# Six idle matrix products behind the sixth expansion of the queries, and the engines' queues in a new order behind the opening

**Profile.** The page is one execution under the profiler, slowest core; times in us unless marked ns, Lnnn a source line. Parts: engine busy times, 40 slices in busy tenths (PEclk is TensorE's granted clock), DMA queues, the critical chain, the costliest instruction groups (busy, mean ns, idle before and its releaser), DMA issues.

```text
span 273.8 us, 6465 instructions; the slowest of 8 cores (268.8 to 273.8 us)
## 1 busy us (share of the span) xinstructions
PE 255.6 (93%) x2451; PEld 219.7 (80%) x2451; DVE 187.2 (68%) x476; ACT 158.2 (58%) x311; POOL 79.5 (29%) x86
## 2 busy tenths in 40 slices
PE   7598799999998999999999999989999999999992
PEld 5477588899987899888887787668888876999992
DVE  3368988898877658896999876367988514146125
ACT  2140237575645354869424779878244899998520
POOL 6293452252432644217932322030000001201001
PEclk9779799999999999999999999999999999999999
DMA  5799799000000000025210001043501000000000
GB/s 101 158 279 305 157 302 288 3 4 0 1 2 2 0 0 2 0 92 183 78 40 19 0 2 22 2 135 94 159 2 23 2 19 2 2 0 22 3 0 19
DMA packets 15118, 17.29 MB, mean 63 GB/s; under 512 B 2080, under 2 KB 10672, under 8 KB 15088
## 3 DMA queue, kind: packets, MB, share of 16 engines
q1 hardware_dynamic: 14288, 16.50, 21.9%
q10 hardware_dynamic: 800, 0.39, 0.6%
HBM read 14.00 MB, written 2.36 MB: 60 GB/s over the span
## 4 chain that ended last, share of the span: by engine, by line
PE 66%; DVE 17%; DMA 5%; issue 4%; ACT 4%; SPq 1%; ACTq 1%; POOL 0%; DVEq 0%; POOLq 0%
PE up_bank L1110 8%; PE down_bank L1135 8%; PE value_bank L1135 8%; DVE most L1367 7%; PE score L953 7%; PE value_bank L1020 4%; DMA wv<-in_L_attn_Wv 3%; PE small L885 3%; PE score L940 3%; PE score L1068 2%; ACT probs L612 2%; PE value_bank L1013 2%; DVE hT L1448 2%; PE score L994 2%; PE score L1054 2%
## 5 line engine op out<-in xcount | busy, mean ns | idle before, releaser
L612 ACT ACTIVATE probs<-score 128x1024 f32<-128x1024 f32 x48 | 47.9, 1025 | 22.7 <-PE score L994 18.1
L1367 DVE TENSOR_REDUCE most<-score 128x4 f32<-128x1024 f32 x32 | 38.1, 1221 | 3.7 <-PE score L1054 2.0
L739 POOL TENSOR_TENSOR rstd<-ve,half 128x2 f32<-128x2 f32 x12 | 8.9, 746 | 107.6 <-DVE ve L1267 107.5
L587 ACT ACTIVATE half_up<-up_bank,half_b 128x256 f32<-128x256 f32 x64 | 26.8, 472 | 20.1 <-PE up_bank L1110 13.7
L1110 PE MATMUL up_bank<-hidT,w 128*128 128x256 f32 x128 | 34.1, 389 | 0.9 <-ACT half_up L587 0.8
L1135 PE MATMUL value_bank<-w,hT 128*128 128x128 f32 x256 | 33.2, 277 | 0.0
L1135 PE MATMUL down_bank<-w,hT 128*128 128x128 f32 x256 | 33.1, 277 | 0.0
L1135 PEld LDWEIGHTS value_bank<-w,hT 128*128 128x128 f32 x256 | 30.9, 192 | 1.2
L1135 PEld LDWEIGHTS down_bank<-w,hT 128*128 128x128 f32 x256 | 30.7, 191 | 1.3 <-issue 0.4
L775 POOL TENSOR_TENSOR shift<-nm,const 16x512 fp32r<-16x512 f32 x16 | 18.3, 1142 | 44.5 <-DVE nm L1340 44.3
L1110 PEld LDWEIGHTS up_bank<-hidT,w 128*128 128x128 f32 x128 | 21.9, 190 | 5.0 <-ACT half_up L587 1.7
(11 more groups left out here) (187 smaller groups left out, 497.8 us busy)
## 6 DMA issues: line engine op xcount, KB each, us to landing
w<-in_L_ffn_w SPq DMA_DIRECT2D x2, 1024.0 KB, 12.7
w<-in_L_ffn_We SPq DMA_DIRECT2D x2, 1024.0 KB, 12.1
by_head<-halves SPq DMA_DIRECT2D x8, 256.0 KB, 2.6
ks<-by_head SPq DMA_DIRECT2D x12, 128.0 KB, 2.9
qs<-by_head SPq DMA_DIRECT2D x12, 128.0 KB, 3.1
qs<-mostT SPq DMA_DIRECT2D x4, 128.0 KB, 2.7
rows<-in_rows SPq DMA_DIRECT2D x1, 448.0 KB, 6.4
rows<-in_rows SPq DMA_DIRECT2D x1, 320.0 KB, 6.6
```

What stands on the lines that cost most here:

```text
L587: last = act.activation(half_up[:, i % 2, ft % 2, :], src, ACT.Identity, scale=0.5, bias=half_b1[:, at])
L612: act.activation(probs[:, x % KEPT, :], src[:, :], ACT.Exp, scale=SCALE).then_inc(probs_ready.sem, 1)
L1367: v.tensor_reduce(most[:, att % 2, :, PAIR * jp:PAIR * jp + PAIR, g].rearrange("p t e -> p e t"), score_of(("most", m)).rearrange("p (e t ...
```

**Starting point.**

| | before |
|---|---|
| median of three runs | 273.56 us (273.35 to 274.66) |
| the profiled execution's own time | 275.59 us |
| its span on the slowest core (core 2) | 273.8 us |
| busy on that core: TensorE, VectorE, ScalarE, GpSimd | 255.6, 187.2, 158.2, 79.5 us |

**Reference program.**

```python
x = L0_attn_hidden_states                      # (16, 256, 128)
xn = _layernorm(x)
x = x + _L0_attn_ref(xn, ...) + _L0_ffn_ref(xn, ...)
xn = _layernorm(x)
x = x + _L1_attn_ref(xn, ...) + _L1_ffn_ref(xn, ...)

def _L0_attn_ref(...):                         # 16 heads of 8, relative positions
    attn = einsum('bhld,bhrd->bhlr', q, k) * scale
    rel = einsum('bhld,lrd->bhlr', q, dist_emb[clip(r - l, -64, 8) + 64]) * scale
    attn = softmax(attn + rel)
    return einsum('bhlr,bhrd->bhld', attn, v) ... @ Wo.T + bo

def _L0_ffn_ref(...):                          # eight experts, the best two count
    h = silu(einsum('td,edf->tef', flat, w1) + b1)
    y = einsum('tef,efd->ted', h, w2) + b2
    out = einsum('te,ted->td', combine, y)

def _L1_attn_ref(...):                         # 16 heads of 8 over 256 keys
def _L1_ffn_ref(...):                          # attention, then eight experts with exact gelu
    out1 = _layernorm(x + attn_out, ln1_g, ln1_b)
    acc = acc + o * gate                       # for each expert
    return _layernorm(out1 + acc, ln2_g, ln2_b)
```

**Change tried.** Behind the sixth expansion of the queries (spread.5) stands a new piece fill.6: six products of 128x128 by 128x512, written to the bank value_bank, ahead of turn_max.1. The branch that chooses a fill's bank is changed for it; no list of before had an entry that took the old branch. From the part behind the opening on, the lists of TensorE, ScalarE, VectorE and GpSimd hold the same pieces in another order. On GpSimd, place.0 (clears the table of placed values) stands ahead of shift.4 and no longer behind shift.9, clear.2 ahead of mask.5, and split.7 behind clear.5. At the end, the products b2.3 and with them the addition add_b2.3 stand behind the last expert's down.63 and add.31.

```diff
--- before.py
+++ after.py
...
-        mix.0 fill.2 scores.0 scores.1 spread.4 scores.2 scores.3 turn_max.0 spread.5 turn_max.1 spread.6 subtract.0
-        subtract.1 spread.7 scores.4 scores.5 turn_x.1 scores.6 scores.7 turn_hid.0 values.0 k.2 turn_max.2 up.0
-        turn_values.0 up.1 subtract.2 logits.0 up.2 turn_max.3 scores.8 v.1 up.3 subtract.3 scores.9 up.4 turn_n1.1
-        values.1 scores.10 mix.1 up.5 scores.11 turn_max.4 q.2 down.0 down.1 subtract.4 down.2 up.6 scores.12 up.7
-        turn_hid.1 scores.13 down.3 turn_max.5 q.3 up.8 down.4 down.5 down.6 spread.8 subtract.5 turn_max.6 down.7
-        spread.9 up.9 subtract.6 scores.14 turn_values.1 spread.10 scores.15 up.10 spread.11 down.8 down.9 spread.12
-        scores.16 turn_max.7 scores.17 k.3 up.11 subtract.7 turn_max.8 values.2 scores.18 scores.19 turn_values.2
-        values.3 up.12 turn_values.3 subtract.8 spread.13 down.10 turn_max.9 turn_ao.0 scores.20 scores.21 down.11
...
+        mix.0 fill.2 scores.0 scores.1 spread.4 scores.2 scores.3 turn_max.0 spread.5 fill.6 turn_max.1 spread.6
+        subtract.0 subtract.1 spread.7 scores.4 scores.5 turn_x.1 scores.6 scores.7 turn_hid.0 values.0 k.2 turn_max.2
+        up.0 turn_values.0 up.1 subtract.2 logits.0 up.2 turn_max.3 scores.8 v.1 up.3 subtract.3 scores.9 up.4
+        turn_n1.1 values.1 scores.10 mix.1 up.5 turn_max.4 scores.11 q.2 down.0 subtract.4 up.6 down.1 down.2 up.7
+        scores.12 turn_hid.1 scores.13 q.3 turn_max.5 down.3 up.8 down.4 down.5 subtract.5 spread.8 down.6 turn_max.6
+        down.7 turn_values.1 spread.9 up.9 subtract.6 scores.14 spread.10 scores.15 up.10 spread.11 down.8 down.9
+        scores.16 turn_max.7 spread.12 scores.17 up.11 k.3 subtract.7 values.2 turn_max.8 up.12 scores.18 scores.19
...
-        score.31 turn_values.21 values.22 turn_hid.3 up.44 up.45 turn_values.22 up.46 up.47 logits.3 values.23 up.48
-        up.49 down.44 down.45 up.50 up.51 up.52 down.46 down.47 turn_values.23 up.53 up.54 down.48 up.55 down.49
-        down.50 down.51 up.56 turn_gates.3 down.52 down.53 b2.3 down.54 up.57 up.58 up.59 up.60 down.55 up.61 up.62
-        down.56 down.57 up.63 down.58 down.59 down.60 down.61 down.62 down.63 turn_ao.5 o.5
+        score.31 values.22 turn_hid.3 turn_values.21 up.44 up.45 logits.3 values.23 up.46 up.47 turn_values.22 up.48
+        up.49 down.44 down.45 up.50 up.51 down.46 up.52 down.47 turn_values.23 up.53 up.54 down.48 down.49 up.55
+        down.50 up.56 down.51 up.57 turn_gates.3 up.58 up.59 down.52 turn_ao.5 down.53 up.60 down.54 down.55 down.56
+        up.61 up.62 down.57 up.63 down.58 down.59 down.60 down.61 down.62 down.63 b2.3 o.5
...
-        compare.0 choose.0 add_mix.1 minus_max.4 partial_max.10 var_x1.1 silu.3 q_low.2 silu.4 partial_max.11
-        norm_x1.1 add.0 partial_max.12 silu.5 partial_max.13 add.1 minus_max.5 silu.6 silu.7 q_low.3 add.2
-        mask_spread.8 minus_max.6 add.3 mask_spread.9 silu.8 mask_spread.10 divide.1 silu.9 partial_max.14
-        mask_spread.11 partial_max.15 add.4 mask_spread.12 minus_max.7 partial_max.16 partial_max.17 minus_max.8
-        k_low.3 silu.10 divide.2 silu.11 partial_max.18 partial_max.19 divide.3 mask_spread.13 minus_max.9
-        partial_max.20 partial_max.21 mask_spread.14 minus_max.10 add.5 mask_spread.15 silu.12 partial_max.22
-        partial_max.23 silu.13 minus_max.11 add_o.0 partial_max.24 partial_max.25 silu.14 add.6 silu.15 add_b2.0
...
+        compare.0 choose.0 add_mix.1 minus_max.4 silu.3 silu.4 var_x1.1 q_low.2 norm_x1.1 silu.5 partial_max.10 add.0
+        partial_max.11 partial_max.12 partial_max.13 minus_max.5 q_low.3 add.1 silu.6 silu.7 add.2 mask_spread.8
+        minus_max.6 silu.8 divide.1 mask_spread.9 add.3 mask_spread.10 silu.9 partial_max.14 mask_spread.11
+        partial_max.15 add.4 minus_max.7 mask_spread.12 partial_max.16 silu.10 partial_max.17 k_low.3 minus_max.8
+        partial_max.18 silu.11 partial_max.19 silu.12 divide.2 minus_max.9 mask_spread.13 divide.3 partial_max.20
+        partial_max.21 mask_spread.14 minus_max.10 mask_spread.15 add.5 partial_max.22 add_o.0 silu.13 partial_max.23
+        minus_max.11 partial_max.24 partial_max.25 add_b2.0 add.6 silu.14 silu.15 partial_max.26 partial_max.27
+        minus_max.12 silu.16 add.7 minus_max.13 var_x.2 take_logits.1 silu.17 norm_x.2 bias1.2 divide.4 router.1
...
-        var_acc.2 centre_acc.2 add.24 norm_acc.2 add.25 add.26 add.27 add.28 add.29 add.30 add_b2.3 add.31 var_acc.3
-        centre_acc.3 add_o.5 norm_acc.3
+        divide.22 router.3 compare.3 add.22 add.23 divide.23 var_acc.2 choose.3 add.24 centre_acc.2 norm_acc.2 add.25
+        add.26 add.27 add.28 add.29 add.30 add.31 add_b2.3 var_acc.3 centre_acc.3 add_o.5 norm_acc.3
...
     "gpsimd": """
         root.0 copy_wk.0 root.1 far.0 spread_copy.0 mask.0 gain_n1.0 mask.1 half_b1.0 root.2 mask.2 shift.0 shift.1
-        root.3 root.4 mask.3 shift.2 shift.3 gain_n1.1 shift.4 root.5 mask.4 shift.5 shift.6 mask.5 shift.7 shift.8
-        mask.6 shift.9 place.0 shift.10 shift.11 mask.7 clear.2 shift.12 shift.13 root.6 shift.14 shift.15 split.0
-        split.1 clear.3 split.2 split.3 split.4 split.5 split.6 split.7 root.7 clear.4 root.8 gain_hid.2 clear.5
+        root.3 root.4 mask.3 shift.2 shift.3 gain_n1.1 place.0 shift.4 root.5 shift.5 shift.6 mask.4 shift.7 clear.2
+        mask.5 shift.8 shift.9 mask.6 shift.10 shift.11 mask.7 shift.12 shift.13 root.6 split.0 shift.14 shift.15
+        split.1 split.2 split.3 clear.3 split.4 split.5 split.6 root.7 clear.4 root.8 gain_hid.2 clear.5 split.7
         root.9 gain_hid.3 root.10 root.11
     """,
 }
@@ -1144,9 +1143,9 @@
                 if what == "fill":
                     if ("scores", 3) not in begun:
                         fill(i, score[1][:, 512:1024])
-                    elif ("up", 0) not in begun:
-                        pe.wait_ge(k_split.sem, k_split.at(0, 2))
-                        fill(i, up_bank[:, :])
+                    elif ("values", 0) not in begun:
+                        pe.wait_ge(q_split.sem, q_split.at(0, 2))
+                        fill(i, value_bank[:, :])
                     else:
                         free_down_bank()
                         for _ in range(i):
```

More of the change, by code:

```diff
@@ L94 @@
-        turn_hid.1 scores.13 down.3 turn_max.5 q.3 up.8 down.4 down.5 down.6 spread.8 subtract.5 turn_max.6 down.7
-        spread.9 up.9 subtract.6 scores.14 turn_values.1 spread.10 scores.15 up.10 spread.11 down.8 down.9 spread.12
-        scores.16 turn_max.7 scores.17 k.3 up.11 subtract.7 turn_max.8 values.2 scores.18 scores.19 turn_values.2
-        values.3 up.12 turn_values.3 subtract.8 spread.13 down.10 turn_max.9 turn_ao.0 scores.20 scores.21 down.11
-        spread.14 subtract.9 turn_max.10 up.13 spread.15 scores.22 subtract.10 scores.23 scores.24 o.0 turn_max.11
@@ new lines @@
+        scores.16 turn_max.7 spread.12 scores.17 up.11 k.3 subtract.7 values.2 turn_max.8 up.12 scores.18 scores.19
+        values.3 subtract.8 spread.13 turn_values.2 down.10 turn_max.9 scores.20 turn_values.3 scores.21 turn_ao.0
+        down.11 spread.14 subtract.9 turn_max.10 up.13 spread.15 scores.22 subtract.10 o.0 scores.23 scores.24
+        scores.25 turn_max.11 turn_gates.0 up.14 down.12 subtract.11 up.15 down.13 b2.0 up.16 scores.26 scores.27
+        down.14 turn_max.12 down.15 turn_max.13 up.17 subtract.12 logits.1 values.4 up.18 subtract.13 turn_values.4
@@ new lines @@
+        scores.28 values.5 scores.29 turn_x.2 up.19 qk.2 scores.30 turn_max.14 up.20 scores.31 qk.3 up.21 subtract.14
+        turn_max.15 values.6 up.22 v.2 turn_values.5 subtract.15 up.23 v.3 turn_values.6 most.0 most.1 values.7
+        down.16 down.17 up.24 down.18 most.2 most.3 down.19 up.25 turn_gates.1 most.4 most.5 down.20 down.21 down.22
+        most.6 most.7 down.23 up.26 down.24 most.8 most.9 up.27 turn_most.2 down.25 b2.1 most.10 up.28 fill.1
+        turn_values.7 most.11 score.0 up.29 down.26 most.12 most.13 up.30 down.27 score.1 most.14 up.31 values.8
@@ new lines @@
+        most.15 score.2 down.28 turn_ao.1 down.29 o.1 down.30 turn_most.3 score.3 score.4 down.31 fill.2 turn_values.8
+        score.5 values.9 score.6 score.7 values.10 turn_values.9 turn_x.3 score.8 score.9 v.4 turn_values.10 values.11
+        score.10 score.11 turn_values.11 values.12 score.12 turn_ao.2 score.13 turn_values.12 score.14 o.2 values.13
+        qk.4 score.15 values.14 turn_hid.2 turn_values.13 turn_values.14 logits.2 values.15 up.32 fill.4 v.5 up.33
+        fill.5 qk.5 turn_values.15 most.16 most.17 up.34 down.32 most.18 down.33 up.35 most.19 most.20 turn_ao.3 up.36
@@ L114 @@
+        down.34 most.21 most.22 up.37 o.3 down.35 most.23 most.24 turn_gates.2 up.38 down.36 most.25 up.39 b2.2
+        most.26 most.27 up.40 down.37 down.38 up.41 most.28 most.29 down.39 up.42 turn_most.4 most.30 most.31 down.40
+        up.43 down.41 score.16 score.17 down.42 down.43 score.18 turn_most.5 score.19 values.16 score.20 score.21
```

(53 more changed lines are left out.)

**Effect.** New time over old: 1.0201, so slower.

| | before | after |
|---|---|---|
| median | 273.79 us (273.35 to 274.66, four runs) | 279.40 us (277.84 to 281.43, four runs) |
| ratio to before, 95% interval | | 1.0201 [1.0144, 1.0259] |
| spans of the eight cores, median | 270.2 us | 274.0 us |
| slowest core of the profiled execution | 273.8 us | 277.9 us |

The changed kernel is 2.0% slower. Some executions, whatever the kernel, show a lower clock on one die or both and take some per cent longer; times, medians and mean clocks are of the others alone. The profiled execution of before is a long one (275.6 us against the median of 273.8 us), so the last row makes the loss on the slowest core look smaller than the first.

The account below looks back on a forecast made before the run. TensorE, busy 93% of the span, was taken to bound the kernel. 273.6 - 1.2 (clock) - 0.5 (reshuffle) + 0.5 (tail) = 272.4 us, 8 times in 10 between 270.6 and 274.3 us.

Parts of the forecast that it names:

- The clock behind the idle products: Behind the sixth expansion: six idle products fit into TensorE's 1.78 us gap, keep the clock up and gain 1.2 us.
- The reshuffle: New order of the engines' lists behind the opening: gains 0.5 us, as TensorE's queue is already dense.
- the tail: End of the kernel: the b2 addition, now between the last expert's addition and the variance, costs about 0.5 us.
- GpSimd's moves: Value table's clearing moves ahead into idle time, last expert's split behind later work; both off the path, no time counted.
- Its sentence for the other side: Whole kernel: VectorE absorbs the clock gain, TensorE's dense stretch gets 1 us of waits, tail adds 0.5: 275.0 us; slower 0.14.

**Why the prediction was wrong.**

- **The clock behind the idle products: right.** The prediction said that six idle matrix products behind the sixth expansion of the queries fit into TensorE's gap of 1.78 us, keep the clock up and give 1.2 us. With these products alone the kernel took 272.7 us against 273.9 us on the same chip, ratio 0.9943 [0.9915, 0.9971]. The granted clock of core 0 went from 0.79 and 0.71 to 1.00 between 24 and 31 us, 1.00 being 2.4 GHz. The products took 1.55 us, and the wait behind them shrank to about 0.4 us. The third exponential starts 1.7 us earlier on the median core with the products alone, and 1.3 us earlier in the changed kernel. The Trainium skill's page "TensorE: Matmul & The Clock Gate", section Part 1: The HAM clock gate, says that the throttled state is the default and that activity releases it; the runs agree on core 0, 1.00 with the products and 0.71 without. It did not work on each core: with the products alone the clock of core 6 was still 0.50 between 28 and 31 us.
- **The reshuffle: the step that failed.** It was given a gain of 0.5 us, with the argument that TensorE's queue was dense already. With the tail, for which another 0.5 us of loss was counted, the new order was to cost nothing. It cost 6.7 us (279.4 us against 272.7 us with the idle products alone). Placed in the first 150 us alone, the new order took 275.7 us; placed behind 150 us alone, 275.7 us as well: 3.0 us each, 6.0 of the 6.7 us. In this kernel a dense queue was no shelter: the pieces met their inputs with almost no slack, and the new order opened waits. The prediction looked at GpSimd's moves one by one and called them off the path, yet with GpSimd's list alone put back TensorE's waits between 50 and 130 us fell from 3.5 to 1.9 us. It left out VectorE's and ScalarE's lists, which changed over 200 us. Its sentence for the other side did name waits in TensorE's dense stretch and put 1 us on them, for 275.0 us (its terms add up to 275.1 us).
- **The main cause in the first half: VectorE is late at the moments when TensorE asks for it.** TensorE's new idle times of 0.77, 1.76 and 0.94 us at 50, 76 and 121 us on core 3, against 0.85 us in the same stretch before, are 2.6 of the 3.0 us. VectorE's lack of spare time is shown to decide it. When its 32 activation products were replaced by copies (23.8 us of work down to 15.5 us), the new and the old order of the first 150 us took the same time, 271.7 and 271.8 us, where they had been 3.0 us apart; the lists of TensorE, ScalarE and GpSimd were the new ones in that run. The copies lower both VectorE's own work and its sharing with GpSimd, so what is shown is the effect of both together. No run put VectorE's list alone back, so whether its own order or that of the engines it serves makes it late is open.
- **What the sharing with GpSimd adds.** GpSimd's layout of maxima took 1.96 us beside VectorE's products and 1.04 us otherwise; VectorE's maximum of 16 columns took 1.81 us beside GpSimd's masking and 0.17 us otherwise, and TensorE waits for exactly these pieces. In sum, the same 476 instructions keep VectorE busy for 190.4 us with the new first part and 187.0 us without, 3.4 us more, and with GpSimd's list put back in the changed kernel for 188.2 us. So the sharing very likely carries a large part of the waits. It is not isolated: a run that moved three of the overlaps away gained nothing (277.4 us), but there VectorE was busy for 191.2 us, as other pieces were stretched in their place. And with the copies VectorE was still busy for 2.7 us more in the new order than in the old one, at no cost in time. In these runs a stretched piece cost time only where VectorE had no room left to take it up. How the loss divides between VectorE's own work and the sharing stays open.
- **The second half: shown in part.** With the new order behind 150 us alone, TensorE's waits there grew from 3.3 to 6.2 us on core 0, and from 3.9 to 5.7 us on the median core, of a loss of 3.0 us; where the rest went is not shown. The larger waits of core 0 are for DMAs whose sources are now made later: the low parts of the sixth attention are queued behind one more maximum of VectorE (0.71 us of wait for the copies), and the fifth attention's maxima are turned seven places later in TensorE's list (0.92 us). Putting both back by hand, with the tail, did not help (276.9 us): on core 0 both waits were gone, but the earlier turn waited 1.49 us for VectorE. So the cause of each wait is read from the trace only.
- **The tail: right.** The prediction took 0.5 us for the b2 addition, moved behind the last expert's; the trace shows 0.64 us (4.13 against 3.49 us from the last expert's addition to VectorE's end). Alone put back, it gave 275.3 us against 275.7 us, too close for the intervals to part.
- **The clock elsewhere: left out.** The gain of the idle products was lost again at other places. The mean granted clock over all cores and executions was 0.990 before, 0.995 with the products alone, 0.994 with the new order in either part, and 0.989 in the changed kernel. The difference of the last two to the products alone is an estimate of what this costs a mean core: 0.001 of 274 us, 0.3 us, for either part, and 0.006, 1.6 us, for both together, of which there are only four executions. In the profiled execution of the changed kernel, the clock dipped to 0.66 to 0.81 between 180 and 185 us on three of the eight cores (4, 5 and 7), and on core 5, the slowest, once more at 200 us; before, all eight cores had 1.00 from 170 to 225 us. These are stretches of core 5 after; the first follows a stretch of 6 us in which TensorE was busy for 4.60 us:

```profile
174.00:180.00 6.00, 4.60 (x80) 3.28 (x72) 3.96 (x14) 3.99 (x8) 2.17 (x4) 1.00 0.25 87
180.00:185.00 5.00, 5.00 (x55) 4.71 (x55) 3.88 (x16) 3.69 (x6) 2.81 (x3) 0.66 0.44 96
...
200.00:205.00 5.00, 4.64 (x27) 4.07 (x27) 2.36 (x3) 1.22 (x3) 0.00 (x0) 0.66 0.00 2
```

  The lower clock costs core 5 about 0.34 x 5 = 1.7 us of full speed in each of the two. No run isolated them; that the new order's waits bring them about is argued from their place only.

**What to carry to other kernels.**

Ask of a reordering not whether the queue of the busiest engine is dense, but how late its suppliers already are: here TensorE was busy 93% of the span and VectorE 68%, and yet 8 us of VectorE's work decided whether a new order of the first half cost 3.0 us or nothing. Time the two halves of a combined change by themselves, since the small one (six idle products, 0.6% faster) was worth having and the large one (the new lists, 6.7 us) hid it. And a wait that is mended by moving one piece can come back under another name, as can a stretched instruction: add up the busiest engine's waits over the stretch and its suppliers' busy time, before and after, and judge the sums, on all cores and not on one.

**What was not expected of the hardware.**

A VectorE instruction of 16 columns took 1.81 us beside one GpSimd instruction, ten times its usual 0.17 us, and did so on all eight cores: here sharing cost the short instruction nearly the whole length of the long one (1.90 us), not a share of its own length.
